# Three pairs of PSUM banks in turn instead of four in the counting loop of a two-layer graph network

## The chip, the cores and the metric

One core of one Trainium2 chip. The metric is device time in microseconds of one execution; lower is better. Before: 852.62 us, the median of 3 runs (851.47 to 853.06).

## The reference

`x` has 3125 nodes of 256 features; `src` and `dst` are 50000 edges, sorted by `dst`. `dst` is drawn as `3125 * u ** 2`, so low-numbered targets have many more edges than high-numbered ones.

```python
def _gcn_conv(x, src, dst, W, b, n):
    xw = x @ W
    deg = segment_sum(ones, dst, n) + 1.0
    dinv = rsqrt(deg)
    coef = dinv[src] * dinv[dst]
    agg = segment_sum(xw[src] * coef[:, None], dst, n)
    return agg + (dinv * dinv)[:, None] * xw + b

h = relu(_gcn_conv(x, ..., W1, b1)); h = relu(_gcn_conv(h, ..., W2, b2))
x = layernorm(x + _gcn_conv(h, ..., W3, b3))
h_sparse = maxk(x @ W_neigh, 32)          # 32 largest of each row, the others 0
neigh = segment_sum(h_sparse[src], dst, n) / maximum(deg_in, 1.0)[:, None]
out = layernorm(x + x @ W_self + neigh)
```

## The kernel before, in words

The kernel never gathers rows. It first builds the dense matrix of edge counts, `AT` (source by target, 25 source tiles of 125 nodes, 3125 targets, fp16), and then does all four aggregations as dense matmuls against it. The order in each engine's program is the order of the code; semaphores alone tie the engines.

**Counting.** The targets are cut into 158 windows of 20 (`NW`, `WIN`), the edges into 391 groups of 128. A step is one pair of a group and a window that meet: 548 steps (`NSTEP`). In a step DVE makes a one-hot of the key (source tile and target within the window, 500 columns, line 888, `keyhot`), once in 8 steps also a one-hot of the source's place in its tile (line 885, `lohot`), and PE multiplies them into the window's bank (line 1293). DVE may be 8 steps (`RING`) ahead of PE, no more.

**Windows, banks and pairs.** Windows are taken from the middle outwards, 78, 79, 77, 80, ..., so 79 pairs (`HW`), numbered 0 to 78 here. Each window has a PSUM bank; the banks are taken in turn (`BANKS`), by a table of bank addresses `bank_at` that is computed on the chip at the start (`banks16`). When a pair's steps are counted, ACT copies its two banks to `AT` (line 703) and, if a later pair will use them, writes zeros to them (line 708), which adds 2 to the semaphore `s_free`. The last pairs are the long ones, since low targets have most edges.

**The gate.** PE doesn't wait for `s_free` itself. Before each 4th step (`GATE`) it waits for `s_go`, which SP raises in a loop over 138 gates (lines 446 to 455): each waits until `s_free` is at least the number of windows begun by the gate's last step. `s_free` starts at `BANKS`. So with 8 banks the windows of the last pair (the 157th and 158th) need 8 + 2 x 75 = 158, the zeros of pair 74.

```python
act.wait_ge(s_cnt, count)                                    # L702
act.activation(ATw[...], P[:, b:b + 2, 0:KEYS]...).then_inc(s_done, 1)
if j < HW - BANKS // 2:                                      # L706
    act.activation(P[:, b:b + 2, 0:KEYS], zero32...).then_inc(s_free, 2)
```

**SP behind its gates.** Only after its last gate does SP issue the transfers of the degree sums (line 462): three rows of `AT` beyond the 125 sources hold each source tile's sum of counts, and are moved from one partition each to 25 partitions of `sums`. There are three batches: 3 transfers of 25 x 4250 bytes (`SUMS[0]`), 6 of 25 x 750 (`SUMS[1]`), and 6 of 25 x 250 (`SUMS[2]`, which need the last window too).

**Degrees.** At step 542 of the 548 (`DEGREES`) PE waits for the first two batches, then sums the degrees of tiles 1 to 4 in `degrees(DB, ...)` (line 1271), bank `DB` = 6; then come the last six steps, then 19 more tiles in bank 7. DVE adds 1 (line 910), POOL raises to the power -1/2 (line 591), DVE and ACT scale `x` by it (lines 936, 940, 719), and the first aggregation starts (line 1319). On ACT the copy of the last pair waits for step 548, on SP the third batch waits for that copy.

**After it** come three convolution layers and the max-k layer with two layer norms, bound by PE in large parts.

Of the kernel before, what the change touches and what calls it, by code (L numbers as in the profile page):

```python
# [23 lines left out]
F32 = mybir.dt.float32  # L24
# [14 lines left out]
NW = 2 * -(-N // (2 * WIN))  # L39
# [7 lines left out]
HW = NW // 2  # L47
# [3 lines left out]
PIECES = 2  # L51
PS = 4 * -(-NSTEP // (4 * PIECES))
NS = PIECES * PS
BANKS = 8
RING = 8
LOS = 8
LORING = 2
# [3 lines left out]
ROUND = 1.5 * 2 ** 23  # L61
# [4 lines left out]
BANK = 512  # L66
# [60 lines left out]
def gnn(nc, x, src, dst, w1, b1, w2, b2, w3, b3, wself, wneigh, out):  # L127
# [79 lines left out]
    def scratch(n, dt=F32):  # L207
        nonlocal o
        n = n if dt is F16 else 2 * n
        o += n  # L210
        a = AT[:, o - n:o]
        return a if dt is F16 else a.bitcast(dt)
# [5 lines left out]
    gend, gprev, gidx, away = scratch(GK), scratch(GK), scratch(GK), scratch(GK)  # L218
    tmpk = scratch(NS)
    places, starts = scratch(4)[0:HW, 0:3], scratch(4)[0:HW, 0:3]  # L220
    eighth = scratch(2)[0:HW, :]

    edge16 = scratch(3 * GX, F16).rearrange("p (q e) -> p q e", q=3)
    hi16 = scratch(GX, F16)
# [11 lines left out]
    jumps, banks16, hops16 = (scratch(2, F16)[0:HW, :] for _ in range(3))  # L236
    signs16 = scratch(2, F16)
    assert o <= NT * AC and NS <= 2048

    P = nc.alloc_psum_tensor("P", [128, BANKS, BANK], F32).ap()  # L240
    Pf = P.rearrange("p b c -> p (b c)")
    KB, LB, WB, CB, HB2 = (5, 7), (1, 0), (4, 6), (0, 1), (6, 0)

# [2 lines left out]
    ROW, COL = ((2, 96), (3, 0)), (1, 500)  # L246
    ENDS, GATES, PREV = (2, 0), (3, 280), (0, 500)

    DB = (NW - 8) % BANKS


    s_dst = sem("targets_loaded")
# [171 lines left out]
    with nc.Block() as block:  # L424
# [220 lines left out]
        def _(act):  # L645
# [17 lines left out]
            def copy_differences(n, q):  # L663

                act.wait_ge(s_diff, n)
                act.activation(q16[:, q, :, :].rearrange("p k e -> p (k e)"), P[:, QB[q], 0:GX], ACT.Copy
                               ).then_inc(s_q16, 1)

            def copy_lo(p):

                act.wait_ge(s_places, p + 1)
                act.activation(steplo[:, p * PS:(p + 1) * PS], P[:, LB[p], 0:PS], ACT.Copy).then_inc(s_tlo, 1)

            copy_differences(1, 2)
            for p in range(PIECES):
                act.wait_ge(s_path, p + 1)
                act.activation(path16[:, p * PS:(p + 1) * PS], P[:, CB[p], 0:PS], ACT.Copy).then_inc(s_p16, 1)
            copy_differences(2, 0)
            for p in range(PIECES):
                act.wait_ge(s_path, PIECES + p + 1)  # L680
                act.activation(win16[:, p * PS:(p + 1) * PS], P[:, HB2[p], 0:PS], ACT.Copy).then_inc(s_w16, 1)
            copy_differences(3, 1)
            copy_lo(0)
            act.wait_ge(s_rows, 1)
            for p, (b, c) in enumerate(ROW):
                act.activation(bank_at[0:1, p * PS:(p + 1) * PS], P[0:1, b, c:c + PS], ACT.Copy)
            act.activation(gate_at[0:1, :], P[0:1, GATES[0], GATES[1]:GATES[1] + NGATE], ACT.Copy)
# [6 lines left out]
            for j in range(HW):  # L694
                if j % LOADS == 0:
                    n = min(LOADS, HW - j)
                    _, ends = nc.values_load_multi_w_load_instructions(
                        ends_at[0:1, j:j + n], engines=[mybir.EngineType.Activation], min_val=1,
                        max_val=NSTEP, skip_runtime_bounds_check_because="counts of steps, at least one")
                b = 2 * j % BANKS  # L700
                act.reg_alu(count, act.to_reg(ends[j % LOADS]), 1, ALU.max)
                act.wait_ge(s_cnt, count)  # L702
                act.activation(ATw[:, :, HW - 1 - j:HW + j + 1:2 * j + 1, :].rearrange("p t b c -> p b t c"),  # L703
                               P[:, b:b + 2, 0:KEYS].rearrange("p b (t c) -> p b t c", c=WIN), ACT.Copy
                               ).then_inc(s_done, 1)
                if j < HW - BANKS // 2:  # L706
                    act.wait_ge(s_done, j + 1)
                    act.activation(P[:, b:b + 2, 0:KEYS], zero32[:, :].unsqueeze(2).broadcast_to([128, 2, KEYS]),  # L708
                                   ACT.Copy).then_inc(s_free, 2)
# [83 lines left out]
        def _(dve):  # L793
            done = [0]

            def link(ins):

                done[0] += 1
                ins.then_inc(s_v, 1)
                dve.wait_ge(s_v, done[0])  # L800
# [16 lines left out]

            dve.tensor_scalar(iota_h, iota_s[:, 0:NW + 2], 0.5, 0.25, ALU.mult, ALU.add)
            m2 = places[:, 2:3]
            link(dve.tensor_scalar(eighth[:, 0:1], m2, 3.0, 0.125, ALU.subtract, ALU.mult))  # L820
            link(dve.tensor_scalar(eighth[:, 0:1], eighth[:, 0:1], ROUND, ROUND, ALU.add, ALU.subtract))
            link(dve.scalar_tensor_tensor(eighth[:, 1:2], eighth[:, 0:1], 8.0, m2, ALU.mult, ALU.is_equal))
            link(dve.tensor_scalar(banks16[:, 0:1], eighth[:, 1:2], -float(BANK * BANKS), float(BANK),
                                   ALU.mult, ALU.add))
            dve.memset(banks16[0:1, 0:1], 0.0)

            dve.tensor_scalar(hops16[:, 0:1], m2, -1.0, None, ALU.mult)
            link(dve.tensor_copy(hops16[:, 1:2], places[:, 0:1]))
# [20 lines left out]
            b, c = PREV  # L849
# [5 lines left out]
            b, c = COL  # L855
# [53 lines left out]
            c = POWERS[0][1]  # L909
            dve.tensor_scalar(deg[:, 1:c], P[0:TR, DB, 1:c], 1.0, None, ALU.add).then_inc(s_degc, 1)  # L910
            dve.wait_ge(s_ident, 1)
# [257 lines left out]
        def _(pe):  # L1169
# [93 lines left out]
            pe.wait_ge(s_tlo, PIECES)  # L1263
            for b in range(BANKS):
                last = pe.matmul(P[:, b, BANK - 1:BANK], q16[:, 0, 0, :], q16[:, 0, 0, 0:1], start=True, stop=True)
# [11 lines left out]
            for s in range(NSTEP):  # L1277
# [5 lines left out]
                if s == DEGREES:  # L1283
                    pe.wait_ge(s_done, HW - 3)
                    for i in range(2):
                        pe.wait_ge(s_sums[i], 16 * 3 * len(SUMS[i]))
                    degrees(DB, range(*POWERS[0]))
                if s % GATE == 0:
# [233 lines left out]
```

## Time and profile before

| | us |
|---|---|
| median of 3 runs | 852.62 |
| lowest, highest | 851.47, 853.06 |
| the profiled execution's own time | 851.3 |
| its span in the trace | 849.0 |
| PE busy, DVE busy, ACT busy | 795.6, 450.9, 220.3 |
| the counting loop, first to last step | 18.3 to 202.8 |

The span leaves 2.3 us of the execution's time outside the traced instructions. PE's share of busy time is high over the whole, but PE, DVE and ACT share the counting loop, the first quarter, on terms of their own, and it is there that the change is made. "SPq" in the rows is SP's own sequencer: here, its gates. Times in a timeline are from the span's start.

### The profile page before, as it was taken

The numbers are of one execution on the slowest core, as the hardware profiler recorded it, in microseconds if no ns is written. First come the engines' busy times: TensorE is split into PE (matmuls) and PEld (weight loads), VectorE is DVE, ScalarE is ACT, GpSimd is POOL, SyncE is SP. The second block draws the span as 40 slices with busy tenths as digits, with TensorE's granted clock in tenths as the row PEclk, the third lists the DMA queues.
The fourth block names the chain that finished last, engine by engine and source line by source line (L and its number), as shares of the span: only waits on it lengthen the run. The fifth ranks groups of instructions, "written<-read, shape, count | busy, mean of one in ns | idle before, by whom it ended". The sixth has DMA issues, their size and how long they took to land.

```text
span 849.0 us, 15726 instructions
## 1 busy us (share of the span) xinstructions
PE 795.6 (94%) x5205; PEld 556.9 (66%) x5205; DVE 450.9 (53%) x1441; ACT 220.3 (26%) x326; POOL 73.8 (9%) x133
## 2 busy tenths in 40 slices
PE   8876788889999999999999999999999999989996
PEld 5433444444564555547455547998999998989996
DVE  7999999998622211223122122267766876333222
ACT  4999999734110110101000000011111111000000
POOL 1000000002000000000000000123233222011000
PEclk9999999999999999999999999999999999999999
DMA  9000000001010000130100024112112242122210
GB/s 208 19 2 0 2 1 1 2 10 39 1 31 1 25 24 24 54 97 2 31 24 1 25 78 97 32 30 82 32 50 72 64 127 70 39 77 77 51 46 24
DMA packets 37693, 35.48 MB, mean 42 GB/s; under 512 B 3591, under 2 KB 37560, under 8 KB 37635
## 3 DMA queue, kind: packets, MB, share of 16 engines
q1 hardware_dynamic: 37219, 34.51, 15.7%
q8 instruction: 35, 0.57, 0.3%
q10 hardware_dynamic: 416, 0.20, 0.1%
q14 instruction: 23, 0.19, 0.1%
HBM read 19.77 MB, written 14.46 MB: 40 GB/s over the span
## 4 chain that ended last, share of the span: by engine, by line
PE 68%; DVE 23%; issue 4%; ACT 3%; POOL 1%; DVEq 0%; ACTq 0%; SPq 0%; POOLq 0%
PE P L1319 30%; PE P L1329 27%; DVE SX L888 13%; PE P L1385 4%; DVE lohot L885 4%; PE P L1440 3%; ACT AT L703 2%; PE P L1368 2%; DVE SX L1144 1%; DVE B L1138 1%; DVE SX L1073 1%; PE P L1428 1%; DVE stats L1080 1%; PE P L1242 1%; PE P L1180 1%
## 5 line engine op out<-in xcount | busy, mean ns | idle before, releaser
L1329 PE MATMUL P<-SX,AT 125*125 125x256 f16 x2500 | 276.8, 273 | 2.2 <-DVE SX L1073 2.2
L1329 PEld LDWEIGHTS P<-SX,AT 125*125 (+1 forms) x2500 | 273.6, 137 | 3.8 <-issue 2.4
L1319 PE MATMUL P<-AT,SX 125*128 (+2 forms) x1400 | 269.8, 352 | 0.3 <-DVE SX L940 0.3
L1319 PEld LDWEIGHTS P<-AT,SX 125*128 125x128 f16 x1400 | 127.5, 97 | 135.1 <-DVE SX L940 0.5
L1293 PE MATMUL P<-SX,lohot 128*128 128x500 f16 x548 | 146.5, 393 | 37.8 <-DVE SX L888 21.5
L888 DVE TENSOR_SCALAR SX<-SX 128x500 f16<-128x500 f16 x548 | 148.4, 345 | 1.0 <-PE P L1293 0.9
L1293 PEld LDWEIGHTS P<-SX,lohot 128*128 128x128 f16 x548 | 75.9, 144 | 107.8 <-issue 88.9
L1005 DVE SCALAR_TENSOR_TENSOR SX<-P,tabs,SX 125x256 f16<-125x256 f32 (+1 forms) x50 | 20.9, 478 | 129.3 <-ACT SX L735 129.3
L703 ACT ACTIVATE AT<-P 128x1000 f16<-128x1000 f32 x79 | 78.2, 990 | 30.5 <-PE P L1293 30.4
L735 ACT ACTIVATE SX<-P,tabs 125x256 f16<-125x256 f32 (+1 forms) x50 | 19.8, 475 | 243.5 <-PE P L1385 243.5
L708 ACT ACTIVATE P<-zero 128x1000 f32<-128x1000 f32 x75 | 75.5, 1007 | 6.9
L1073 DVE SCALAR_TENSOR_TENSOR SX<-P,tabs,SX 125x256 f32<-125x256 f32 x50 | 21.7, 474 | 76.8 <-PE P L1329 72.6
L1015 DVE TENSOR_SCALAR SX<-P 128x1000 f16<-128x1000 f32 (+1 forms) x14 | 15.2, 1089 | 68.9 <-PE P L1319 42.2
L885 DVE TENSOR_TENSOR lohot<-SX 128x1000 f16<-128x1000 f16 x69 | 46.5, 674 | 1.0 <-PE P L1293 0.9
L609 POOL TENSOR_TENSOR SX<-SX,B 125x1024 f32<-125x1024 f32 (+1 forms) x7 | 14.8, 2115 | 343.3 <-DMA SX<-in_x 343.3
L1138 DVE MAX8 B<-SX 125x8 f32<-125x256 f32 x100 | 37.5, 415 | 9.7 <-ACT SX L761 9.3
L1144 DVE MATCH_REPLACE8 SX<-B,SX 125x256 f32<-125x256 f32 x100 | 40.2, 409 | 0.1
L1440 PE MATMUL P<-W,DG 128*125 128x512 f16 x150 | 34.6, 379 | 1.0 <-DVE DG L1114 1.0
L776 ACT ACTIVATE SX<-SX 125x256 f16<-125x256 f32 (+1 forms) x25 | 9.6, 417 | 86.3 <-DVE SX L1148 86.3
L1024 DVE TENSOR_TENSOR SX<-P,SX 128x1000 f16<-128x1000 f32 (+1 forms) x7 | 7.6, 1087 | 43.7 <-ACT SX L726 43.7
L1067 DVE TENSOR_SCALAR SX<-SX,mv,rstd 125x256 f32<-125x256 f32 x50 | 18.9, 419 | 18.6 <-POOL rstd L603 18.6
L1440 PEld LDWEIGHTS P<-W,DG 128*125 128x125 f16 x150 | 20.0, 136 | 11.1 <-DVE DG L1114 1.2
(164 smaller groups left out, 380.2 us busy)
## 6 DMA issues: line engine op xcount, KB each, us to landing
SX<-xparts SPq DMA_DIRECT2D x15, 448.0 KB
SX<-in_x SPq DMA_DIRECT2D x12, 448.0 KB
xparts<-SX SPq DMA_DIRECT2D x10, 448.0 KB
base<-SX SPq DMA_DIRECT2D x25, 112.0 KB
SX<-base SPq DMA_DIRECT2D x6, 448.0 KB
out<-SX SPq DMA_DIRECT2D x12, 224.0 KB
xparts<-SX SPq DMA_DIRECT2D x23, 112.0 KB
SX<-xparts SPq DMA_DIRECT2D x15, 52.0 KB
```

What stands on the lines that cost most here:

```text
L703: act.activation(ATw[:, :, HW - 1 - j:HW + j + 1:2 * j + 1, :].rearrange("p t b c -> p b t c"), P[:, b:b + 2, 0:KEYS].rearrange("p b (t c) ...
L708: act.activation(P[:, b:b + 2, 0:KEYS], zero32[:, :].unsqueeze(2).broadcast_to([128, 2, KEYS]), ACT.Copy).then_inc(s_free, 2)
L885: dve.tensor_tensor(lohot[:, s // LOS % LORING, 0:TR, :], iota_lo, steplo[:, s:s + LOS].unsqueeze(1).broadcast_to([128, TR, LOS]), ALU.is_ ...
L888: dve.tensor_scalar(keyhot[:, s % RING, :], iota_key, stepkey[:, s:s + 1], None, ALU.is_equal).then_inc(s_hots, 1)
L1073: last = dve.scalar_tensor_tensor(ring_tile(k, j), P[0:TR, bank + j // 2, (j % 2) * D:(j % 2 + 1) * D], scale[:, bass.ds(t0 + j, 1)], ring ...
L1138: dve.max(top8[0:TR, v, r, :], row).then_inc(s_topk, 1)
L1144: dve.match_replace(neigh_left[v], top8[0:TR, v, r, :], row, GONE).then_inc(s_topk, 1)
L1293: pe.matmul(Pf[:, bass.ds(bank[s % LOADS], KEYS)], lohot[:, s // LOS % LORING, :, s % LOS], keyhot[:, s % RING, :], start=False, stop=True ...
L1319: last = pe.matmul(P[:, 2 * (k % 2) + h, 0:nt * TR], lhs, rhs, start=first and u == 0 and a == 0, stop=final and u == n - 1 and a == 1)
L1329: last = pe.matmul(P[0:TR, bank + j // 2, (j % 2) * D:(j % 2 + 1) * D], lhs, rhs, start=first and u == 0 and a == 0 and j % 2 == 0, stop=f ...
L1385: last = pe.matmul(P[0:TR, 6 + j // 2, (j % 2) * D:(j % 2 + 1) * D], hT[:, a, kt, j * TR:(j + 1) * TR], w, start=kt == 0 and (a, b) == PRO ...
L1440: last = pe.matmul(P[0:TR, 6 + slot2(k, j), :], x1T[:, slot2(k, j), a, h, :], W4p[h][b], start=h == 0 and (a, b) == PRODUCTS[0], stop=h == ...
```

## The change

`BANKS` goes from 8 to 6, so windows take six banks in turn, and pairs three places. `BANK0` = 4 is where window 0 of the order starts, so that the last three pairs lie in the same banks as before (0 and 1, 2 and 3, 4 and 5). PSUM is still allocated in 8 banks (`ALL`). `DB`, the first of the two banks of the degree sums, was bank 6 by a formula and is bank 6 (`BANKS`) now; these two banks are no longer used by windows. The table of bank addresses wraps at 6 with an offset, for which DVE has one more small operation on 79 elements. ACT now zeroes the banks of 76 pairs (0 to 75) instead of 75, PE opens 6 banks ahead of the loop instead of 8, and `s_free` starts at 6. No wait in the code is changed by hand; the gates' values (windows begun) are the same.

```diff
--- before.py
+++ after.py
@@ -51,7 +51,11 @@
 PIECES = 2
 PS = 4 * -(-NSTEP // (4 * PIECES))
 NS = PIECES * PS
-BANKS = 8
+
+BANKS = 6
+ALL = 8
+
+BANK0 = (4 - (NW - 2)) % BANKS
 RING = 8
 LOS = 8
 LORING = 2
@@ -218,7 +222,7 @@
     gend, gprev, gidx, away = scratch(GK), scratch(GK), scratch(GK), scratch(GK)
     tmpk = scratch(NS)
     places, starts = scratch(4)[0:HW, 0:3], scratch(4)[0:HW, 0:3]
-    eighth = scratch(2)[0:HW, :]
+    wraps = scratch(4)[0:HW, 0:3]
 
     edge16 = scratch(3 * GX, F16).rearrange("p (q e) -> p q e", q=3)
     hi16 = scratch(GX, F16)
@@ -237,7 +241,7 @@
     signs16 = scratch(2, F16)
     assert o <= NT * AC and NS <= 2048
 
-    P = nc.alloc_psum_tensor("P", [128, BANKS, BANK], F32).ap()
+    P = nc.alloc_psum_tensor("P", [128, ALL, BANK], F32).ap()
     Pf = P.rearrange("p b c -> p (b c)")
     KB, LB, WB, CB, HB2 = (5, 7), (1, 0), (4, 6), (0, 1), (6, 0)
 
@@ -246,7 +250,7 @@
     ROW, COL = ((2, 96), (3, 0)), (1, 500)
     ENDS, GATES, PREV = (2, 0), (3, 280), (0, 500)
 
-    DB = (NW - 8) % BANKS
+    DB = BANKS
 
 
     s_dst = sem("targets_loaded")
@@ -697,7 +701,7 @@
                     _, ends = nc.values_load_multi_w_load_instructions(
                         ends_at[0:1, j:j + n], engines=[mybir.EngineType.Activation], min_val=1,
                         max_val=NSTEP, skip_runtime_bounds_check_because="counts of steps, at least one")
-                b = 2 * j % BANKS
+                b = (BANK0 + 2 * j) % BANKS
                 act.reg_alu(count, act.to_reg(ends[j % LOADS]), 1, ALU.max)
                 act.wait_ge(s_cnt, count)
                 act.activation(ATw[:, :, HW - 1 - j:HW + j + 1:2 * j + 1, :].rearrange("p t b c -> p b t c"),
@@ -817,12 +821,13 @@
 
             dve.tensor_scalar(iota_h, iota_s[:, 0:NW + 2], 0.5, 0.25, ALU.mult, ALU.add)
             m2 = places[:, 2:3]
-            link(dve.tensor_scalar(eighth[:, 0:1], m2, 3.0, 0.125, ALU.subtract, ALU.mult))
-            link(dve.tensor_scalar(eighth[:, 0:1], eighth[:, 0:1], ROUND, ROUND, ALU.add, ALU.subtract))
-            link(dve.scalar_tensor_tensor(eighth[:, 1:2], eighth[:, 0:1], 8.0, m2, ALU.mult, ALU.is_equal))
-            link(dve.tensor_scalar(banks16[:, 0:1], eighth[:, 1:2], -float(BANK * BANKS), float(BANK),
+            link(dve.tensor_scalar(wraps[:, 2:3], m2, float(BANK0), None, ALU.add))
+            link(dve.tensor_scalar(wraps[:, 0:1], wraps[:, 2:3], BANKS / 2 - 1, 1.0 / BANKS, ALU.subtract, ALU.mult))
+            link(dve.tensor_scalar(wraps[:, 0:1], wraps[:, 0:1], ROUND, ROUND, ALU.add, ALU.subtract))
+            link(dve.scalar_tensor_tensor(wraps[:, 1:2], wraps[:, 0:1], float(BANKS), wraps[:, 2:3], ALU.mult, ALU.is_equal))
+            link(dve.tensor_scalar(banks16[:, 0:1], wraps[:, 1:2], -float(BANK * BANKS), float(BANK),
                                    ALU.mult, ALU.add))
-            dve.memset(banks16[0:1, 0:1], 0.0)
+            dve.memset(banks16[0:1, 0:1], float(BANK0 * BANK))
 
             dve.tensor_scalar(hops16[:, 0:1], m2, -1.0, None, ALU.mult)
             link(dve.tensor_copy(hops16[:, 1:2], places[:, 0:1]))
```

ACT, the last pairs of the loop, before (703 is the copy, 708 the zeros; the names in brackets are semaphores waited for):

```order
L701 REGISTER_ALU
L703 ACTIVATE AT<-P 128x2x25x20 [waits step_counted]
L708 ACTIVATE P<-zero 128x2x500 [waits window_pair_evacuated]
L701 REGISTER_ALU
L703 ACTIVATE AT<-P 128x2x25x20 [waits step_counted]
L697 TENSOR_LOAD DG
L701 REGISTER_ALU
L703 ACTIVATE AT<-P 128x2x25x20 [waits step_counted]
```

The same place of the changed kernel, whose line numbers are 4 higher on ACT and SP:

```order
L705 REGISTER_ALU
L707 ACTIVATE AT<-P 128x2x25x20 [waits step_counted]
L712 ACTIVATE P<-zero 128x2x500 [waits window_pair_evacuated]
L705 REGISTER_ALU
L707 ACTIVATE AT<-P 128x2x25x20 [waits step_counted]
L712 ACTIVATE P<-zero 128x2x500 [waits window_pair_evacuated]
L701 TENSOR_LOAD DG
L705 REGISTER_ALU
```

The first copy in each piece is that of pair 74, the next that of pair 75, which now has zeros behind it.

SP, from its last gates on, in the changed kernel (as before but for the line numbers):

```order
L453 TENSOR_LOAD DG [waits window_banks_free]
L457 REGISTER_ALU
L457 REGISTER_ALU [waits window_banks_free]
L466 DMA sums<-AT 25x1x2125 [waits window_banks_free,window_pair_evacuated]
L466 DMA sums<-AT 25x1x2125 x2
L466 DMA sums<-AT 25x1x375 [waits window_pair_evacuated]
L466 DMA sums<-AT 25x1x375 x5
```

Nothing moved in SP's order: the sums' transfers stand behind every gate, and the last gates' value stays 158, reached by the zeros of pair 75 now.

## Rows read from the trace of the kernel before

**Rows 1.** Page: span, the chain's shares by line (4), the steps' matmuls (5).

```profile
span 849.0 us, 15726 instructions
...
PE P L1319 30%; PE P L1329 27%; DVE SX L888 13%; PE P L1385 4%; DVE lohot L885 4%; PE P L1440 3%; ACT AT L703 2%; PE P L1368 2%; DVE SX L1144 1%; DVE B L1138 1%; DVE SX L1073 1%; PE P L1428 1%; DVE stats L1080 1%; PE P L1242 1%; PE P L1180 1%
...
L1293 PE MATMUL P<-SX,lohot 128*128 128x500 f16 x548 | 146.5, 393 | 37.8 <-DVE SX L888 21.5
```

**Rows 2.** Groups by line on ACT, 22 to 150 us: count, busy, mean; idle before.

```profile
L708 ACT ACTIVATE P<-zero 128x1000 f32<-128x1000 f32 x63 | 63.4, 1007 | 5.8
L703 ACT ACTIVATE AT<-P 128x1000 f16<-128x1000 f32 x64 | 63.2, 987 | 0.0
```

**Rows 3.** Waits of PE, 42 to 124 us: total, times, longest.

```profile
PE P L1293 <- SPq L455: 13.6, 15, 1.0
```

**Rows 4.** Timeline of PE, 116 to 125 us: start, us, instruction, idle before it.

```profile
123.00 2.05 PE L1293 MATMUL P<-SX,lohot 128*128 128x500 f16 x8 [0.65 <-SPq L455]
```

**Rows 5.** Timeline of ACT, two copies and the zeros between them.

```profile
120.76 0.99 ACT L703 ACTIVATE AT<-P 128x1000 f16<-128x1000 f32 x1
121.83 1.01 ACT L708 ACTIVATE P<-zero 128x1000 f32<-128x1000 f32 x1
122.78 0.98 ACT L703 ACTIVATE AT<-P 128x1000 f16<-128x1000 f32 x1
```

**Rows 6.** Groups by line on DVE, 123.4 to 200 us.

```profile
L888 DVE TENSOR_SCALAR SX<-SX 128x500 f16<-128x500 f16 x232 | 62.6, 343 | 0.0
L885 DVE TENSOR_TENSOR lohot<-SX 128x1000 f16<-128x1000 f16 x29 | 19.5, 671 | 0.0
```

**Rows 7.** Timeline of ACT, pairs 74, 75 and 76 of 0 to 78.

```profile
177.85 1.00 ACT L703 ACTIVATE AT<-P 128x1000 f16<-128x1000 f32 x1 [1.69 <-PE P L1293]
178.95 1.01 ACT L708 ACTIVATE P<-zero 128x1000 f32<-128x1000 f32 x1
181.87 1.00 ACT L703 ACTIVATE AT<-P 128x1000 f16<-128x1000 f32 x1 [1.92 <-PE P L1293]
186.09 1.01 ACT L703 ACTIVATE AT<-P 128x1000 f16<-128x1000 f32 x1 [3.21 <-PE P L1293]
```

**Rows 8.** SP's queue, timeline, then issue of line 462.

```profile
182.39 25.60 SPq L462 DMA_DIRECT2D sums<-AT  x15
...
L462 SPq DMA_DIRECT2D sums<-AT x15: 662/683/4007, 182.4 to 207.3; - x15
```

**Rows 9.** Timeline of PE, the last steps and what follows.

```profile
200.83 0.36 PE L1271 MATMUL P<-one,sums 75*125 75x1 f16 x4 [0.38 <-DMA sums<-AT]
201.06 1.69 PE L1293 MATMUL P<-SX,lohot 128*128 128x500 f16 x6
202.58 1.21 PE L1271 MATMUL P<-one,sums 75*125 75x1 f16 x19
204.04 1.22 PE L1319 MATMUL P<-AT,SX 125*128 125x500 f16 x5 [0.25 <-DVE SX L940]
```

**Rows 10.** Timeline of DVE and of POOL, same place.

```profile
201.64 0.16 DVE L910 TENSOR_SCALAR tabs<-P 125x4 f32<-125x4 f32 x1
...
201.89 1.02 POOL L591 TENSOR_TENSOR tabs<-tabs 125x4 f32<-125x4 f32 x1 [197.34 <-DVE tabs L910]
```

**Rows 11.** Stretches: PE busy (count), granted clock of PE, DMA share, GB/s.

```profile
9.00:12.40 3.40, 3.40 (x15) 0.50 1.09 257
...
842.00:845.20 3.20, 0.07 (x1) 1.00 0.00 0
845.30:849.00 3.70, 0.00 (x0) 0.50 0.25 69
```

**Rows 12.** Line 1242 on PE, part at each clock: ns min/median/max.

```profile
L1242 PE MATMUL P<-AT x24: 280/287/436, 10.7 to 16.1; 128*128 128x276 f16 x18, 7*128 7x276 f16 x6
```

**Rows 13.** Timeline of DVE, the start.

```profile
2.32 0.15 DVE L821 TENSOR_SCALAR AT<-AT 79x1 f32<-79x1 f32 x1
...
3.48 0.29 DVE L832 CAST AT<-AT 128x256 f16<-128x256 f32 x1 [0.24 <-POOL AT L579]
```

**Rows 14.** Timeline of PE, the first four steps.

```profile
18.27 1.07 PE L1293 MATMUL P<-SX,lohot 128*128 128x500 f16 x4 [0.48 <-SPq L455]
```

## The prediction

> **What bounds the kernel now.** I read the page first. The chain that ended last has 13% of the span on line 888 and 4% on line 885, DVE's one-hots of the counting loop, and 2% on line 703, ACT's copies; PE's matmul of a step, line 1293, is busy for 146.5 us and has no share there [rows 1]. So the loop is paced by DVE and by ACT in turn, and the change takes away places between PE and ACT. Next, ACT alone: from 22 to 150 us it makes 64 copies with no idle time before any and 63 zeroings with 5.8 us before them, the wait for its own copy [rows 2]. In this stretch ACT never lacks work, and a pair takes it 122.78 - 120.76 = 2.02 us [rows 5]. Third, PE's waits there: 13.6 us in 15 waits are for SP's gates [rows 3], so for banks. The timeline has the last of them: zeros end at 121.83 + 1.01 = 122.84, and PE starts at 123.00 after an idle 0.65 us that SP ended [rows 4, 5]. After it DVE has no idle time until 200 us: 62.6 + 19.5 us of instructions, which overlap a little, in 76.6 us [rows 6]. So **up to 123 us ACT's zeros set when steps may go; from 123 us to the end of the loop DVE sets it.** Last, the end of the loop: SP issues the first of the degree sums' transfers at 182.39 [rows 8], PE stands 0.38 us at line 1271 until they have landed, at 200.83 [rows 9], and the first aggregation starts at 204.04 after DVE and POOL [rows 9, 10].
>
> **The change, part by part.**
>
> *One place fewer in the ring.* Gate by gate, the steps that waited for the zeros of pair j now wait for those of pair j + 1. ACT's own row of copies does not move as long as it stays fed. With three places: when zeros end, PE starts 0.16 us later (122.84 to 123.00 [rows 4, 5]) and four steps take it 1.07 us [rows 14]. That finishes what the gate held back of the pair that ACT wants after the next one, and ACT is busy for 2.02 us meanwhile. 2.02 - 0.16 - 1.07 = 0.79 us of margin, so ACT is still never idle, and its zeros keep their times. The zeros that set PE's pace at 122.84 are therefore followed by a pair's 2.02 us more before the same steps may go, and since the stretch behind is DVE's without a gap, nothing wins it back: **+2.02 us** for all steps after 123 us. The bounds of this term: nothing, if the idle places were spare; and 4 us, if steps held back by a gate let ACT run dry once more. I take 2.02 since the margin is positive.
>
> *ACT zeroes pair 75 too.* That is 1.01 us of work at a place where ACT stands idle 3.21 us before the copy of the pair after it [rows 7]; it delays no copy. But SP's last gates need s_free = 158, which was reached with the zeros of pair 74 (copy at 177.85, zeros until 178.95 + 1.01 = 179.96) and is now reached with those of pair 75. Its copy started at 181.87 [rows 7], now 2.02 later at 183.89, its zeros end 2.11 after that as pair 74's did (179.96 - 177.85), at 186.00. That is **6.04 us later** than 179.96. PE does not mind: the last pair's steps come later than that, since pair 76 was copied only at 186.09 in the kernel before. SP does: its transfers of the sums stand behind the last gate. Before, the first was issued 2.43 us after the zeros (179.96 to 182.39), and PE was released 18.44 us after that (182.39 to 200.83) [rows 8, 9]. The same two intervals from 186.00 give an issue at 188.43 and PE's release at **206.87**. PE comes to that wait at 200.45 + 2.02 = 202.47 and stands 4.4 us instead of 0.38. The 6.04 us take the place of the 2.02, they are not added to it. What is queued behind this wait on PE: 4 small matmuls, the last six steps, 19 degree matmuls and the first aggregation; ACT's last copy waits for the six steps, SP's last six transfers for that copy, and DVE and POOL for the 4 small matmuls. Bounds of the transfers' time: nine issues at the shortest, 0.66 us [rows 8], are 6 us of issue, with which they would land before 202.47, and this term would fall to the 2.02; an issue took up to 4.01 us, so a little more than 18.44 is possible too. I take 18.44, since neither descriptors nor addresses change.
>
> *Caught up behind the wait.* During 4.4 us DVE finishes its one-hots, of which eight may be ahead and six are left. Before, line 910 came at 201.64 because DVE was still at them [rows 10], though its four matmuls ended at 200.83 + 0.36 = 201.19 [rows 9]. So that side gains 0.4 us, and PE's six steps, free of DVE, some 0.1: PE would come to line 1319 about 0.1 later than the operand does, and the shift there is 5.7 us: **-0.3 us**.
>
> *PE's clock.* In the last microseconds PE stops at 842.07; the granted clock is 1.00 to 845.2 and 0.50 from 845.3 on [rows 11]. So idle time of the size of this wait (4.4 us) can bring PE down to 1.2 GHz. The one stretch with work at that level, 9.0 to 12.4 us [rows 11], shows the price: line 1242 takes 436 ns there and 280 at 2.4 GHz [rows 12]; its 276 columns need twice the array time. A low stretch as long, 3.4 us, lying behind the wait costs half of it, 1.7 us, less what the first aggregation waits for its operand anyway (0.25 us at 204.04 [rows 9], and less time than that a few times more): I take **+1.3 us**. Ends: 0 if it does not fall, or falls and rises within the wait; 2.5 if it stays low longer. The Trainium skill (TensorE: Matmul & The Clock Gate, on HAM oscillation) says that waiting for a DMA for a few microseconds between bursts of matmuls brings the engine back to its low clock, so that the next burst starts cold. By that rule the sum is with this term, 7.0; without it, 5.7. What rows 11 show of the end agrees with it; no row of before shows work after such a wait.
>
> *The rest.* DVE's added operation is like the one at 2.32, 0.15 us and 0.18 to the next (2.32 to 2.50); DVE then stands 0.24 us for POOL at 3.48 [rows 13], which hides it, and beyond that cover it would cost 0.2. Two bank openers fewer save PE less than 0.1 us in a loop whose first steps wait for SP anyway [rows 14]. Early in the loop steps wait for a bank sooner than before; that is the ring term seen from its start, and no second one, since ACT has work without a gap from 22 us on [rows 2]. All at 0. Behind the loop the same banks are used as before.
>
> **Sum:** 6.04 - 0.3 + 1.3 = **+7.0 us**. Against the profiled execution's own time, 851.3 + 7.0 = 858.3. That execution lies 1.3 below the median of the runs, 852.62, to which I add the same: **859.6 us**.
>
> **The rivals.**
> 1. *The clock does not fall behind the wait.* For it: 4.4 us is short, and on both sides of it PE is busy. Against it: it was 1.00 while PE worked and 0.50 soon after PE had stopped at 842.07 [rows 11]. Time: 5.7 more, 858.3.
> 2. *Only the ring is felt.* The transfers land before 202.47 because they need far less than 18.44 us where SP issues them later. For it: half of the issues take 0.68 us or less [rows 8]. Against it: the longest took 4.01 us, so the queue was full then, and nothing that could have slowed it is gone. Time: +2.0, 854.6.
> 3. *No slower at all: three places are enough.* PE fills one place while ACT copies one and zeroes it, and a third is ready; the steps held back at 123 us come in time. It decides if PE's stand for banks (13.6 us in all [rows 3]) is time that DVE needs anyway. For it: DVE's 8 one-hots ahead are a second store, and with it PE catches up at 1.07 us for four steps, where DVE needs 76.6 / 232 x 4 = 1.32 [rows 6]. Against it: DVE is blocked as soon as 8 are made, and after 123 us it has no gap to catch up in. Time: 0, 852.6. The Trainium skill (Perfetto Trace Analysis, on matmuls) asks for independent groups to rotate through banks so that the evacuation of one overlaps the matmuls of the next; with three pairs that still holds, and by that rule alone the time stays.
>
> **How the numbers follow.** Forecast 0.60, rival 1 0.22, rival 2 0.08, rival 3 0.05; 0.05 is left, of which 0.02 for something faster, 0.03 for more than 7 + 2.9 us. The range holds the first two: from 5.7 less 1.6 us for transfers that land somewhat sooner, 4.1, which is 856.7, to 6.04 + 2.5 + 0.8 (the spread of the runs below and above the median is 1.2 and 0.4), 9.3, which is 862. I widen to **856.5 to 862.5**. A measurement here can tell 0.2%, 1.7 us, from no change; all but rival 3 and the faster remainder are over it: faster 0.02, same 0.05, slower 0.93.
>
> **What would show it.** In the changed kernel: ACT's copies still without idle time up to about 145 us; PE's waits for SP more, by about the same 2 us plus; PE's last wait for a gate at about 125; the copy of pair 75 near 183.9 with zeros behind it; SP's first sums transfer at 188.4; PE idle over 4 us at its line of degree matmuls, ended by the DMA, near 206.9; a granted clock under 1.00 behind it; the first aggregation at 210 to 211.5 and the same length as before from there to the end. The forecast is wrong if the transfers land in 14 us or less, if ACT shows idle time before its copies early (ring term too small), or if the stretch after the first aggregation takes up the delay.

## The result, and the profile after

The changed kernel takes **863.34 us** (median of 4 runs, 862.38 to 867.07) where the kernel before takes 852.84 in the same comparison (851.47 to 853.08): a ratio of 1.0126, 95% interval 1.0098 to 1.0153. That is slower by 10.5 us, and 0.8 us above the range forecast (856.5 to 862.5). In a second job six more executions of it had a median of 862.21 (861.42 to 866.76), just inside that range, beside 853.21 of the kernel before: ratio 1.0097, interval 1.0060 to 1.0135.

Where the profiled execution (its own time 863.34, span 861.2) put the time can be followed place by place, with the rows of before named by group. Line numbers of ACT and SP are 4 higher than before, those of DVE and PE 5.

**The ring.** Groups by line on ACT, 22 to 142 us, to be compared with [rows 2] (count, busy, mean; idle before):

```profile
L712 ACT ACTIVATE P<-zero 128x1000 f32<-128x1000 f32 x59 | 59.4, 1007 | 5.4
L707 ACT ACTIVATE AT<-P 128x1000 f16<-128x1000 f32 x60 | 59.2, 987 | 0.0
```

Sixty copies, none with idle time before it: ACT is fed as before. Of PE's waits between 40 and 130 us those for SP's gates are again the most:

```profile
PE P L1298 <- SPq L459: 17.4, 19, 1.0
```

17.4 us in 19 waits, where the same stretch of before has 13.8 in 16 (13.6 in 15 from 42 to 124 us [rows 3]).

Most of these waits cost nothing, which the prediction didn't see. It took PE's last long wait for a gate, at 123 us, as the place up to which ACT's zeros set the pace. But a wait of PE delays the loop only if DVE then has to stand too, and DVE stands for PE for the last time much earlier, at about 77 us in the kernel before:

```profile
75.37 1.01 ACT L708 ACTIVATE P<-zero 128x1000 f32<-128x1000 f32 x1
76.54 3.09 PE L1293 MATMUL P<-SX,lohot 128*128 128x500 f16 x12 [0.96 <-SPq L455]
77.01 0.68 DVE L885 TENSOR_TENSOR lohot<-SX 128x1000 f16<-128x1000 f16 x1 [0.25 <-PE P L1293]
```

and in the changed kernel:

```profile
77.50 1.01 ACT L712 ACTIVATE P<-zero 128x1000 f32<-128x1000 f32 x1
78.67 3.09 PE L1298 MATMUL P<-SX,lohot 128*128 128x500 f16 x12 [0.95 <-SPq L459]
79.14 0.68 DVE L890 TENSOR_TENSOR lohot<-SX 128x1000 f16<-128x1000 f16 x1 [0.24 <-PE P L1298]
```

Each time zeros end, SP's gate lets PE go 0.16 us later, and PE lets DVE go. From there to 200 us no instruction of DVE has idle time before it in either trace, so the loop makes up for PE's waits for gates between 77 and 123 us, 10.1 of the 13.6 us in the kernel before. The ring's loss is the 79.14 - 77.01 = 2.13 us by which DVE's last stand moved, 0.12 of it from the start (below).

**The last gates and the sums.** ACT's timeline around pairs 74 and 75, against [rows 7], and SP's queue, against [rows 8]:

```profile
19.84 1.00 ACT L707 ACTIVATE AT<-P 128x1000 f16<-128x1000 f32 x1 [2.93 <-PE P L1298]
```

```profile
181.08 1.01 ACT L712 ACTIVATE P<-zero 128x1000 f32<-128x1000 f32 x1
183.97 1.00 ACT L707 ACTIVATE AT<-P 128x1000 f16<-128x1000 f32 x1 [1.88 <-PE P L1298]
185.07 1.01 ACT L712 ACTIVATE P<-zero 128x1000 f32<-128x1000 f32 x1
188.22 1.00 ACT L707 ACTIVATE AT<-P 128x1000 f16<-128x1000 f32 x1 [2.15 <-PE P L1298]
```

```profile
188.51 26.75 SPq L466 DMA_DIRECT2D sums<-AT  x15
```

The copy of pair 75 starts at 183.97 (forecast 183.89), its zeros end at 186.08, and the first transfer is issued at 188.51 (forecast 188.43). PE at the end of the loop, against [rows 9]:

```profile
201.95 0.64 PE L1298 MATMUL P<-SX,lohot 128*128 128x500 f16 x2 [0.18 <-DVE SX L893]
206.92 0.56 PE L1276 MATMUL P<-one,sums 75*125 75x1 f16 x4 [4.32 <-DMA sums<-AT]
207.33 2.68 PE L1298 MATMUL P<-SX,lohot 128*128 128x500 f16 x6
209.81 2.13 PE L1276 MATMUL P<-one,sums 75*125 75x1 f16 x19
211.79 2.25 PE L1324 MATMUL P<-AT,SX 125*128 125x500 f16 x5
```

PE is at the wait at 206.92 - 4.32 = 202.60, which is 2.15 later than before (200.83 - 0.38 = 200.45); 0.12 of that is an earlier part, since ACT's first copy starts at 19.84 here and at 19.72 before, and 2.03 is the ring's. It is let go at 206.92 (forecast 206.87). Up to here the times came as forecast. Then the six steps take 2.68 us instead of 1.69 and the 19 degree matmuls 2.13 instead of 1.21, and the first aggregation starts at 211.79, where 210 to 211.5 was forecast.

**The clock.** Stretches of PE (length, busy with count, granted clock, DMA share, GB/s), against [rows 11]; first those around the wait, then around a stand of PE in layer 4:

```profile
202.60:206.40 3.80, 0.00 (x0) 1.00 0.22 25
206.40:209.80 3.40, 2.88 (x10) 0.50 0.00 0
209.80:213.20 3.40, 3.40 (x24) 0.50 0.02 5
213.20:216.60 3.40, 3.40 (x10) 0.50 0.13 23
216.70:220.00 3.30, 3.30 (x17) 1.00 0.49 144
```

```profile
762.90:766.10 3.20, 1.06 (x10) 1.00 0.51 141
766.30:769.50 3.20, 3.20 (x17) 0.50 0.36 94
770.00:773.00 3.00, 3.00 (x30) 1.00 0.32 68
```

The granted clock is 0.50 (1.2 GHz) for 10.2 us from 206.4, not for 3.4, and once more from 766.2 to 769.6, behind a stand of 2.2 us that the kernel before has too, at 752.3, without a fall. Two more stretches at 0.50, which the profile of the kernel before hasn't, lie in the counting loop:

```profile
52.80:56.20 3.40, 3.40 (x10) 0.50 0.00 0
63.00:66.40 3.40, 3.40 (x10) 0.51 0.02 5
```

PE never stood for more than 1.0 us at a time there. They cost nothing: the same kernel profiled again has two at other places (37.5 and 47.7 us), a_deg_wide below has one, and all three come to the wait 182.7 to 182.8 us after ACT's first copy.

So the 12.2 us between the two spans are: 0.1 at the start, 2.0 ring, 4.0 more to the release, and 6.1 behind it, most of it PE's clock, as the runs below show. The medians moved by only 10.5 because the profiled execution of the changed kernel is at the median of its runs (863.34), and that of the kernel before 1.5 us below its own (851.3 against 852.84). In the profiles ACT's first copy comes either at 19.7 to 19.9 or at 20.8 to 21.1 us, besides two late ones, and 19.72 is one of the early ones.

### The profile page after: what moved, and what is told of

It is laid out like the page before. It is cut to its first block, busy times and chain, and to the rows that moved or that the text cites. A ratio compares the mean times of both kernels' runs of the same rounds, so it can differ in the third digit from the quotient of the medians.

```text
span 861.2 us, 15725 instructions
## 1 busy us (share of the span) xinstructions
PE 803.3 (93%) x5203; PEld 560.6 (65%) x5203; DVE 449.9 (52%) x1442; ACT 221.9 (26%) x327; POOL 73.8 (9%) x133
## 4 chain that ended last, share of the span: by engine, by line
PE 69%; DVE 17%; issue 4%; ACT 4%; SPq 3%; DMA 1%; POOL 1%; DVEq 0%; ACTq 0%; POOLq 0%
PE P L1324 29%; PE P L1334 28%; DVE SX L893 10%; PE P L1390 4%; PE P L1445 3%; ACT AT L707 3%; DVE lohot L890 3%; PE P L1373 2%; SPq L446 1%; SPq L466 1%; PE P L1298 1%; PE P L1433 1%; ACT P L712 1%; DVE SX L1078 0%; DMA SX<-in_x 0%
## 5 line engine op out<-in xcount | busy, mean ns | idle before, releaser
L1298 PE MATMUL P<-SX,lohot 128*128 128x500 f16 x548 | 149.2, 402 | 38.3 <-SPq L459 21.1
L739 ACT ACTIVATE SX<-P,tabs 125x256 f16<-125x256 f32 (+1 forms) x50 | 19.7, 474 | 243.6 <-PE P L1390 243.6
```

The costliest lines, as they stand in the source:

```text
L1298: pe.matmul(Pf[:, bass.ds(bank[s % LOADS], KEYS)], lohot[:, s // LOS % LORING, :, s % LOS], keyhot[:, s % RING, :], start=False, stop=True ...
```

## Experiments

All stand beside the kernel before in the same job: 853.0 (29 runs, 851.16 to 859.81) in the first, 853.34 (25 runs, 851.33 to 859.54) in the second, 853.21 (24 runs, 851.33 to 859.8) in the third. These spreads are 1% wide, so medians tell a few us; what tells a single microsecond is the profiled execution, cut at ACT's first copy and at the first aggregation (line 1319 of before). The numbers are starts from the timelines; "low" is where the granted clock was 0.50 behind the loop's end.

| profiled execution | span | first copy | to first aggregation | from there to the end | low |
|---|---|---|---|---|---|
| before | 849.0 | 19.72 | 184.32 | 644.96 | none |
| changed | 861.2 | 19.84 | 191.95 | 649.41 | 206.4 to 216.6, 766.2 to 769.6 |
| changed, again | 860.8 | 21.11 | 192.03 | 647.66 | 208.2 to 218.4 |
| a_sums_early | 852.7 | 19.74 | 186.36 | 646.60 | 756.5 to 759.9 |
| b_sums_early | 850.3 | 21.02 | 184.34 | 644.94 | none |
| b_sums_late | 864.4 | 24.20 | 192.11 | 648.09 | 209.1 to 219.3, 768.8 to 772.2 |
| a_pe_busy | 855.6 | 19.79 | 189.97 | 645.84 | none |
| b_delay2 | 852.1 | 19.85 | 185.37 | 646.88 | 755.9 to 759.3 |
| a_delay14 | 853.0 | 21.01 | 186.80 | 645.19 | none |
| a_deg_wide | 859.5 | 20.98 | 191.31 | 647.21 | 207.9 to 211.3, 764.3 to 767.7 |

### The changed kernel once more: after_again

> The changed kernel once more, beside the others on the same chip: 862.4 to 863.5, wait for the sums 4.3 us, clock at half behind it; the part before step 540, counted from ACT's first copy, 2.0 us longer than in the kernel before.

862.21, a little under the 862.4 expected; the wait is 4.38 us. PE comes to it 182.77 us after the first copy, 2.04 later than in the kernel before (180.73), and from the first copy to the first aggregation it takes 192.03 us (191.95 the first time). It has no fall in layer 4, and is 1.75 us shorter from there to the end.

### Taking the late sums away: a_sums_early, b_sums_early

SP issues the three large transfers of the sums between gates, in both kernels:

```diff
+EARLY = (104, 108, 112)
                     sp.sem_inc(s_go, 1)
+                    if j0 + j in EARLY:
+                        c = EARLY.index(j0 + j)
+                        (a, b), = SUMS[0]
+                        sp.wait_ge(s_done, last_pair(SUMS[0]) + 1)
+                        sp.dma_start(sums[c * NT:(c + 1) * NT, TR * a:TR * b],
+                                     ATt[TR + c:TR + c + 1, :, TR * a:TR * b]).then_inc(s_sums[0], 16)
...
             for i, pieces in enumerate(SUMS):
+                if i == 0:
+                    continue
```

> Three pairs, but the first three transfers of the degree sums (25 x 4250 bytes) are issued one at a time behind gates 104, 108 and 112 (150 to 165 us), no longer behind the last gate. Theory (ring 2.0, late sums 4.0 more, clock behind the wait 4.0): the second batch is still issued at 188.5 us but lands within 8 us, before PE comes to it at 202.6; no wait at line 1271, no fall of the clock there, first aggregation at about 206; +1.9 us against the kernel before, 854.5 to 855. Rival (the loss is the ring's and the clock's own, the wait for the sums would be replaced by another): first aggregation still after 209, time 858 or more. Rival (the ring costs nothing): 852.5.

> Four pairs (the kernel before) with the same early transfers. Theory: only the 0.38 us wait at line 1271 goes, and DVE's one-hots are the next bound there, so 0 to -0.4 us: 852.4 to 852.8. If issuing on SP between gates held up gates, it would be slower than before; then the same loss is in a_sums_early.

With three pairs: 857.11 (ratio 1.0040, 1.0017 to 1.0063), 2 us over the 855 expected; with four: 853.78 (1.0020, 0.9995 to 1.0044), 1 us over what was expected and not told from the kernel before. PE's timeline of a_sums_early:

```profile
202.38 0.34 PE L1285 MATMUL P<-one,sums 75*125 75x1 f16 x4
202.58 1.77 PE L1307 MATMUL P<-SX,lohot 128*128 128x500 f16 x6
204.19 1.21 PE L1285 MATMUL P<-one,sums 75*125 75x1 f16 x19
206.10 0.58 PE L1333 MATMUL P<-AT,SX 125*128 125x500 f16 x2 [0.70 <-DVE SX L954]
```

No wait at the four degree matmuls, and they start at 202.38. The first aggregation comes 186.36 us after the first copy, 2.0 us after that of b_sums_early (184.34). So the ring alone costs 2.0 us, and the other 5.6 us before the first aggregation (191.95 against 186.36) come with the late sums: the wait, and the clock behind it. The medians of the two lie 3.3 apart, not 2.0 as expected; the table shows 1.66 us of that behind the first aggregation, with a fall of the clock at 756.5. This was no part of any theory or rival and is followed below.

### The late sums alone: b_sums_late

Four pairs, and one line on SP ahead of its transfers:

```diff
+            sp.wait_ge(s_cnt, 506)
             for i, pieces in enumerate(SUMS):
```

> Four pairs, nothing of the change but its late transfers: SP waits for step 506 (about 188.4 us in the kernel before) ahead of the first sums transfer. Theory: PE waits at line 1271 from 200.5 to 206.9 us (6.4 us), the clock falls to half behind it, first aggregation at 211 to 212, shift of the tail 10 us as in the changed kernel: 862 to 863.5, although the ring has four places. Rival (the ring's own loss is larger than 2 us and the two add up): this kernel comes out clearly under the changed one, 859 or less.

863.52 (ratio 1.0120, 1.0086 to 1.0154), at the upper end of what was expected and as much as the changed kernel, though nothing of the ring was touched. This profiled execution started 4.5 us later (first copy at 24.20); issue and release:

```profile
193.03 26.75 SPq L463 DMA_DIRECT2D sums<-AT  x15
```

```profile
211.44 0.56 PE L1272 MATMUL P<-one,sums 75*125 75x1 f16 x4 [6.51 <-DMA sums<-AT]
211.85 2.67 PE L1294 MATMUL P<-SX,lohot 128*128 128x500 f16 x6
214.32 2.13 PE L1272 MATMUL P<-one,sums 75*125 75x1 f16 x19
```

From issue to release 18.41 us, against 18.44 before and 18.41 in the changed kernel: the release follows the issue, whatever the ring. PE waits 6.51 us here instead of 4.32, since it comes 2 us sooner.

### The clock behind the wait: a_pe_busy, a_pe_half, a_deg_wide

The changed kernel with 76, or 38, matmuls of 128 columns into bank 7 ahead of the wait:

```diff
                     pe.wait_ge(s_done, HW - 3)
+                    run_ahead(76, DB + 1)
```

> The changed kernel with 76 matmuls of 128 columns into the unused bank 7 just ahead of PE's wait for the sums, about 4.3 us of work in a wait of 4.3 us. Theory (the clock fell because PE stood still): granted clock stays 1.00 from 202 to 217 us, the wait for the DMA all but goes, the release stays at 206.9, first aggregation at 209.8, tail 4 us earlier than in the changed kernel: 858 to 859.5. Rival (the clock is independent of this wait): no gain, 862 to 863.5, or a loss by the added matmuls.

857.93 (ratio 1.0064, 1.0043 to 1.0086), at the lower end of what was expected, against 862.2 to 863.3 without them. Timeline and stretches of PE:

```profile
202.39 4.40 PE L1185 MATMUL P<-one 128*128 128x128 f16 x76
206.95 0.36 PE L1276 MATMUL P<-one,sums 75*125 75x1 f16 x4 [0.15 <-DMA sums<-AT]
207.17 1.68 PE L1299 MATMUL P<-SX,lohot 128*128 128x500 f16 x6
208.69 1.21 PE L1276 MATMUL P<-one,sums 75*125 75x1 f16 x19
209.76 1.01 PE L1325 MATMUL P<-AT,SX 125*128 125x500 f16 x4
```

```profile
202.40:206.80 4.40, 4.39 (x77) 1.00 0.21 26
206.80:210.20 3.40, 3.24 (x32) 1.00 0.00 0
```

Added work that nobody needs makes the kernel 4 to 5 us faster by the medians, which are of different jobs. The release is still at 206.95, so nothing else moved; the six steps are back to 1.68 us. Span less first copy is 835.8 here and 839.7 in the changed kernel's second profile, which has no fall in layer 4 either: **the clock behind the wait costs 3.9 us.**

> As a_pe_busy, but 38 matmuls instead of 76, about 2.1 us of work, which leaves PE idle for 2.2 us before the degree sums. Theory (it is how long PE stands that lowers the clock, and a stand of 2.2 us does it in some executions only, as at 763 us in the changed kernel but not at 752 us in the one before): runs in two groups, near 858 and near 862, median between. Rival (any wait for the transfers lowers it): all at 861 to 863.5. Other rival (a wait of 2.2 us never does here): all as a_pe_busy, 857 to 858.6.

862.25 (ratio 1.0087, 1.0058 to 1.0116): one execution of 8 at 858.53, the others from 861.47 up. The profiled one:

```profile
211.10 0.36 PE L1276 MATMUL P<-one,sums 75*125 75x1 f16 x4 [2.18 <-DMA sums<-AT]
```

PE stood 2.18 us, and the fall came at 212.7, after it worked again, for 6.8 us. Filling half the wait is nearly as bad as filling none. The median isn't between two groups as the theory had it: by the times alone, the rival that any wait lowers the clock fits all but the one at 858.53 (the profiled one, at 865.95, had its first copy only at 24.0 us).

The third asks why the clock stayed low for 10.2 us and not for 3.4. The small matmuls, here of the changed kernel again, write 128 columns instead of one:

```diff
-                    last = pe.matmul(P[0:TR, bank, t:t + 1], sums[...], one16[0:3 * NT, 0:1],
+                    last = pe.matmul(P[0:TR, bank, t:t + 128], sums[...], one16[0:3 * NT, 0:128],
```

> The changed kernel with the degree sums' matmuls 128 columns wide instead of 1 (the further columns hold copies and are overwritten or not read). Theory (the clock stays at half for 10.2 us behind the wait, not for 3.4, because the 19 matmuls of one column leave the array nearly idle for 2.1 us): the same wait, but the clock is back to 1.00 at about 213 instead of 216.6 us, 1.0 to 1.7 us won: 861.5 to 862.5. Rival (their width is nothing to it, the fall itself lasts that long): 863.3, clock low until 216.6.

861.62 (ratio 1.0077, 1.0049 to 1.0104), 0.6 under the changed kernel in the same job, whose interval is wider than that. The profile is plainer:

```profile
204.20:207.80 3.60, 0.00 (x0) 1.00 0.20 24
208.00:211.20 3.20, 3.08 (x12) 0.50 0.00 0
211.40:214.80 3.40, 3.19 (x29) 1.00 0.03 6
```

```profile
208.12 0.66 PE L1276 MATMUL P<-one,sums 75*125 75x128 f16 x4 [4.40 <-DMA sums<-AT]
208.58 2.70 PE L1298 MATMUL P<-SX,lohot 128*128 128x500 f16 x6
211.08 1.38 PE L1276 MATMUL P<-one,sums 75*125 75x128 f16 x19
212.29 1.01 PE L1324 MATMUL P<-AT,SX 125*128 125x500 f16 x4
```

The wait is the same (4.40 us), but the clock is at 0.50 for 3.4 us (207.9 to 211.3) and not for 10.2, and 19 matmuls 128 times as wide take 1.38 us instead of 2.13. With one column each the low stretch behind a wait of over 4 us was 10.2 us in all three profiled executions (the changed kernel twice, b_sums_late); with 128 columns it was 3.4 in the only one. So the narrow matmuls are the likely reason why the clock stayed down, shown by one execution against three. This one fell in layer 4 again; from the first copy to the end it takes 838.5 us, the changed kernel's first profile, which has that fall too, 841.4. Less the fall of 1.7 it is 1.0 us longer than a_pe_busy: an estimate of what 3.4 us at 0.50 cost behind the wait.

### Whether a delay is only a delay: b_delay2, a_delay14

Both are the kernels with early sums plus matmuls of 128 columns at step 542: four pairs with 36, three pairs with 25.

```diff
                     pe.wait_ge(s_done, HW - 3)
+                    run_ahead(36, DB + 1)
```

> Four pairs, early transfers, and 36 matmuls of 128 columns in the spare bank 7 (2.0 us) at step 542: a plain delay of the whole tail by as much as the ring's place costs, with nothing of the ring in it. Theory (a delay of 2 us moves PE's stand of 2.2 us at layer 4, about 752 us in the kernel before, to a point where the clock falls behind it, which costs 1.7 us more): 3.3 to 3.7 us over b_sums_early, near 857, with a granted clock under 1.00 near 756 us. Rival (the 1.3 to 1.7 us that a_sums_early has over its 2.0 come from three pairs as such): 2.0 us over b_sums_early, 855.5 or less.

> a_sums_early with 25 such matmuls (1.4 us) at the same step. Theory (it is where the stand at layer 4 falls): the tail is now 3.4 us later than in the kernel before, the clock does not fall at layer 4, and the added 1.4 us are won back there: 856 to 857.3, no more than a_sums_early. Rival (delays add up): 1.4 us over a_sums_early, 858 to 858.7.

b_delay2: 855.51 (ratio 1.0000, 0.9981 to 1.0018, though its median is 2.3 us over that of the kernel before). That is 1.7 us over b_sums_early, which is the rival's number and half of the theory's; the total doesn't decide, and the profile has to tell. The 36 matmuls moved the first aggregation by only 1.0 us, not 2.0, since DVE had been the later one there. But with four pairs and nothing of the ring, the fall in layer 4 is there, and 644.94 has become 646.88:

```profile
752.60:755.80 3.20, 1.28 (x12) 1.00 0.23 60
756.00:759.20 3.20, 3.11 (x15) 0.50 0.47 95
760.00:763.00 3.00, 3.00 (x30) 1.00 0.61 171
```

a_delay14: 855.19 (ratio 1.0028, 1.0002 to 1.0053), under the 856 to 857.3 expected. It has more to do than a_sums_early, yet its first aggregation comes only 0.4 us later after the first copy, and its median is 1.9 us lower; its profiled execution has no fall in layer 4 and 645.19 to the end. So the 1.7 us are not of three pairs as such: they came with four pairs (b_delay2) and stayed away with three (a_delay14, a_pe_busy). Where the stand of 2.2 us falls in time doesn't settle it either: the changed kernel had the fall in one profile (stand from 762.8 us) and not in the other (from 764.1). What decides it stays open. The medians are from two jobs, so the comparison between them is weaker than the rows.

### One place fewer still: a_two_pairs

The ring laid over banks 2 to 5, with the early transfers; the edit in part:

```diff
-BANKS = 6
+BANKS = 4
+BASE = 2
...
-                b = (BANK0 + 2 * j) % BANKS
+                b = BASE + (BANK0 + 2 * j) % BANKS
```

> Two pairs in turn (banks 2 to 5) instead of three, with the early transfers of a_sums_early so that the sums don't weigh in. Theory (a place costs one pair's 2.02 us only while the margin 2.02 - 0.16 - 1.07 = 0.79 us is positive): with two places the steps held back at the gate are those of the very pair that ACT wants next, so ACT stands idle about 0.16 + 1.07 us before most copies where ACT paces the loop; worked out pair by pair with the case's own step counts that is 40 to 50 us more in the loop than the kernel before, and ACT's copies show idle time ended by PE in most pairs: about 898. Rival (every place costs 2 us, whatever their number): +4 us, 857 to 859.

902.33 (ratio 1.0559, 1.0500 to 1.0618; 898 was expected). ACT, 22 to 190 us:

```profile
L717 ACT ACTIVATE AT<-P 128x1000 f16<-128x1000 f32 x62 | 62.0, 1001 | 44.0 <-PE P L1308 44.0
L722 ACT ACTIVATE P<-zero 128x1000 f32<-128x1000 f32 x61 | 61.4, 1007 | 5.6
```

44 us of idle time before 62 copies, where three pairs had none. The ring's price isn't so much per place: from the first copy to the first aggregation it is 184.34 us with four places and 186.36 with three, as long as ACT stays fed, and 232.82 with two, where it doesn't. Its profile shows PE at 1.2 GHz in eight stretches of the loop; whether they add to this no run separates.

### Towards a better kernel: b_deg_early, a_deg_early

Early transfers, the degree sums at step 528, and DVE's two additions among the one-hots (the edit in part; the second addition is at step 540):

```diff
-            DEGREES = NW - 8 + NG + 1
+            DEGREES = 528
...
+                if s == 536:
+                    dve.wait_ge(s_dcol, 1)
+                    dve.tensor_scalar(deg[:, 1:c], P[0:TR, DB, 1:c], 1.0, None, ALU.add).then_inc(s_degc, 1)
```

> Four pairs, early transfers, and the degree sums taken at step 528 instead of 542 and after 548, with DVE's two additions among the one-hots (steps 536 and 540), so that POOL's powers are ready when the loop ends. Theory: DVE (910), POOL (591, 1.02 us) and the 19 matmuls (1.21 us) leave the path between the last step and line 1319, which then starts about 1.2 us after the last one-hot instead of 2.3: -1.0 to -1.7 us, 851.3 to 852. Rival: PE's small matmuls or the additions on DVE lengthen the loop by as much: 852.5 to 853.5.

> Three pairs, otherwise as b_deg_early. Theory: 2.0 us above b_deg_early (the ring's term alone), 853.3 to 854. Rival: equal to it, if what the earlier degree sums give makes up the place: 851.3 to 852.

852.08 with four pairs (ratio 0.9987, 0.9964 to 1.0011) and 855.76 with three (1.0027, 1.0005 to 1.0048). The first is not shown to beat the kernel before, as its interval holds 1. Its first aggregation comes 183.71 us after the first copy, 0.6 sooner than before, not 1.0 or more. The medians of the two are 3.7 apart, not 2.0, and 855.76 is over the 854 expected. Up to the first aggregation they are 2.0 apart (185.72 against 183.71), the ring's term once more; the profiled execution with three pairs has the fall in layer 4 (at 755.8), the one with four has not.

## Why the prediction was wrong

Apart from one reading of the counting loop, its chain of causes was found in the trace, up to the release to about 0.1 us. The step that failed is the term for PE's clock: +1.3 where it measured 3.9. That took the time out of the range; a second loss by the clock, in layer 4, was not forecast at all.

- **Ring, +2.02**: 2.03 by PE's arrival at the wait, 2.0 by a_sums_early against b_sums_early. The size is right. The reading beside it is not: ACT's zeros set the pace up to 77 us, not up to 123 us, and the waits for gates between the two cost nothing, which is what rival 3 made its case depend on. The size didn't depend on it, since zeros come a pair's 2.02 us apart at either place.
- **Late sums, 6.04 to the release**: 206.92 against 206.87, and b_sums_late has a loss of the same size with four pairs. Right, with the 18.44 us that the transfers were taken to need.
- **Caught up, -0.3, so 5.7 to the first aggregation**: a_pe_busy, which has no clock term, has 189.97 - 184.32 = 5.65. Right. It ends 0.9 us later than that behind the first aggregation (645.84 against 644.96), which the prediction did not have and no run explains.
- **PE's clock, +1.3, between 0 and 2.5**: this is the step that failed. Measured 3.9 (a_pe_busy against after_again). The fall itself was forecast. Its length was taken from the one low stretch with work of the trace before, 3.4 us; it was 10.2. For 3.4 us the price was about right: a_deg_wide, with a stretch that long, lost about 1.0. Its 128 columns in place of one are the likely reason for the shorter stretch. The upper end of 2.5 came from no row and should have been open.
- **Layer 4, not in the prediction**: 1.7 us in the executions in which the clock falls behind PE's stand of 2.2 us. Rows of before had the stand, but no fall behind it, so nothing there warned. The prediction expected the same length as before behind the first aggregation; it was 649.41 against 644.96.
- **The step to the median, +1.3**: the profiled execution of before lay that far below its median; that of the changed kernel lies at its median. So the sum of 7.0 is 5.0 us short of the shift between the profiles (12.0 by their own times), and 3.5 short of that between the medians. That the second miss is the smaller one is chance: it depends on which executions lie in the middle of four.
- The rivals: 1 (no fall), 2 (only the ring) and 3 (three places are enough) are refuted, the first by the clock rows, the second by the release, the third by the ring's 2.0 in b_sums_early and a_sums_early. The Trainium skill's rule on HAM oscillation (TensorE: Matmul & The Clock Gate), that a DMA wait of a few microseconds makes the next matmuls start cold, agrees with the trace: 1.00 up to 206.4, 0.50 from there. The Trainium skill's rule on rotating through banks (Perfetto Trace Analysis, Matmuls) holds for the overlap, which ACT's copies without idle time show, but the overlap is not the whole price.

Sum for the profiled executions, from ACT's first copy on: 5.65 to the first aggregation without the clock, 0.88 behind it that nothing explains, 3.88 and 1.67 of clock, 12.08; with 0.12 at the start that is 861.2 - 849.0 = 12.2, where the prediction had 7.0.

## What to carry to other kernels

Before taking a buffer away from a ring, look for everything that stands behind its last release in program order; here one extra zeroing, hidden on its own engine, moved SP's last gate by 6 us and with it the transfers that the next stage begins with. Price a new wait of PE by its length and by the clock behind it, and look at what PE does first when it starts again: behind the same wait the clock was low for 10.2 us with 19 matmuls of one column, and for 3.4 with 128 columns. Where such a wait can't be removed, unneeded matmuls of 128 columns in a spare bank can be cheaper than standing still. Moving the transfers forward was better than both: a_sums_early is 2.9 us shorter than a_pe_busy from the first copy to the end. And a wait on one engine costs only what the engine that sets the pace can't make up: of PE's waits for gates, those after 77 us cost nothing.

## What the runs showed of the hardware

- The stand of 2.2 us in layer 4 was followed by 3.4 us at 0.50, for about 1.7 us, in eight of the fourteen profiled executions, and not in the others, of nearly the same program. So a delay in one place can seem to cost more or less than itself far behind it.
- In the counting loop the clock fell for 3.4 us without any long stand: PE waited 0.95 us between bursts of 1 to 3 us there (before 52.8 us in the changed kernel). In the loop, which ACT and DVE pace, such stretches cost nothing that shows.
- Twice an execution began with 17.1 us at 0.50 (b_sums_late and a_pe_half, from 7.7 and 7.9 us), and ACT's first copy came at 24.2 and 24.0 us instead of 19.7 to 21.1. From the first copy on, the loop took the same time to 0.1 us in the profiles with the same ring and the same order on PE. Nine executions of the kernel before, at 856.9 to 857.4 us, have a mean granted clock of 0.986 where those up to 855 have 0.992 to 0.998; that fits such a start, but none of them was profiled.
- The sums' transfers, three of 25 x 4250 bytes from one partition each and six of 25 x 750, needed 18.4 to 18.5 us from first issue to release in each of the seven profiles with all of them behind SP's last gate, matmuls beside them (a_pe_busy) or not.
